# A reordered beginning of a fused attention and feed-forward layer, with the weight clipping on another engine and filler matrix products

**Profiler page.** How to read it: one execution, slowest core, us unless ns; L and a number is a source line. 1 busy time by engine, 2 the same in 40 slices (tenths; PEclk the granted TensorE clock), 3 DMA queues, 4 the chain that set the end, 5 groups by cost and what they waited for, 6 DMA issues and landing times.

```text
span 911.5 us, 13889 instructions
## 1 busy us (share of the span) xinstructions
PE 844.5 (93%) x4774; PEld 580.7 (64%) x4774; DVE 707.1 (78%) x1350; ACT 511.6 (56%) x921; POOL 678.8 (74%) x603
## 2 busy tenths in 40 slices
PE   6677888999999999999999999999999999999987
PEld 4344444577766667676766666676767666666666
DVE  4576865988889797979888897979788888975454
ACT  4244655665656565565666565655746565546521
POOL 2059785878878787978788787879787787789951
PEclk9767898999999999999999999999999999999999
DMA  6421041303131321313131312313131313110100
GB/s 197 104 60 45 12 117 26 83 23 106 44 107 45 94 58 43 103 25 103 32 105 45 108 44 65 87 32 102 30 102 40 106 45 83 45 47 1 47 24 24
DMA packets 51062, 59.39 MB, mean 65 GB/s; under 512 B 9552, under 2 KB 36496, under 8 KB 50928
## 3 DMA queue, kind: packets, MB, share of 16 engines
q1 hardware_dynamic: 49168, 57.23, 23.3%
q10 hardware_dynamic: 1824, 1.28, 0.7%
HBM read 21.25 MB, written 8.91 MB: 33 GB/s over the span
## 4 chain that ended last, share of the span: by engine, by line
PE 67%; DVE 17%; ACT 7%; POOL 4%; issue 2%; DMA 1%; SPq 0%; POOLq 0%; ACTq 0%
PE bST L1096 10%; PE bMX L1117 9%; PE bU L1080 8%; DVE shift L850 6%; PE bL L1071 3%; PE bGF L1201 3%; PE bGF L1202 3%; PE bGF L1181 3%; PE bGA L1151 3%; DVE hl L897 3%; PE bL L1201 3%; PE bU L1181 3%; PE bL L1202 3%; ACT E L660 2%; PE bGA L1146 2%; PE bL L1193 2%
## 5 line engine op out<-in xcount | busy, mean ns | idle before, releaser
L660 ACT ACTIVATE E<-bST 128x512 f32<-128x512 f32 x512 | 289.6, 596 | 265.4 <-PE bST L1096 263.8
L850 DVE TENSOR_REDUCE shift<-bMX 128x1 fp32r<-128x512 f32 x496 | 328.0, 678 | 84.2 <-PE bMX L1117 81.5
L576 POOL TENSOR_TENSOR esum<-esum,E 128x512 f32<-128x512 f32 x256 | 321.4, 1289 | 15.9 <-ACT E L660 15.8
L1096 PE MATMUL bST<-CQS,KS 106*128 106x512 f32 x512 | 220.0, 435 | 2.6 <-ACT E L660 2.4
L1117 PE MATMUL bMX<-KS,CQX 98*128 98x512 f32 x496 | 213.8, 437 | 7.4 <-DVE shift L850 3.2
L576 POOL TENSOR_TENSOR esum<-E 128x512 f32<-128x512 f32 x128 | 161.3, 1288 | 53.8 <-ACT E L660 53.8
L1096 PEld LDWEIGHTS bST<-CQS,KS 106*128 106x128 f32 x512 | 98.1, 192 | 73.0 <-issue 39.1
L1117 PEld LDWEIGHTS bMX<-KS,CQX 98*128 98x128 f32 x496 | 97.0, 196 | 36.8 <-DVE shift L850 14.4
L1080 PE MATMUL bU<-E,V 128*32 128x512 f32 x1024 | 118.4, 603 | 0.0
L580 POOL TENSOR_TENSOR hl<-w1nat,hh 128x512 fp32r<-128x512 f32 x32 | 41.1, 1285 | 48.8 <-ACT hh L766 48.8
L1080 PEld LDWEIGHTS bU<-E,V 128*32 128x32 f32 x1024 | 30.3, 111 | 70.7 <-issue 59.3
(11 more groups left out here) (220 smaller groups left out, 1508.0 us busy)
## 6 DMA issues: line engine op xcount, KB each, us to landing
KS<-gst SPq DMA_DIRECT2D x366, 64.0 KB, 4.9
xg<-in_L_attn_h_t SPq DMA_DIRECT2D x16, 512.0 KB, 4.5
x<-in_L_attn_h_t SPq DMA_DIRECT2D x16, 512.0 KB, 4.9
out<-w1nat SPq DMA_DIRECT2D x64, 128.0 KB, 3.8
CQS<-CQX SPq DMA_DIRECT2D x16, 192.0 KB, 2.5
KS<-gst ACTq DMA_DIRECT2D x18, 64.0 KB, 3.6
E<-in_L_attn_W_O SPq DMA_DIRECT2D x1, 1024.0 KB
w1nat<-in_L_ffn_W SPq DMA_DIRECT2D x1, 1024.0 KB, 8.2
```

The lines of the kernel that those rows point to most:

```text
L576: g.tensor_tensor(esum[:, j, :], first, E[:, (q + kt) % NE, j, :], ALU.add).then_inc(es_done, 1)
L660: a.activation(E[:, q % NE, j, :], ST[n % 2][:, :], ACT.Exp, scale=SCALE).then_inc(e_done, 1)
L850: v.reduce_max(shift[b % 2][:, m % NT, KM + m // NT:KM + m // NT + 1], mx_bank(b, m)[0][:, :], AX.X).then_inc(mx_done, 1)
L1096: mm(ST[n % 2][:, :], KS[st.par][:, gr * G + j, kt * P:(kt + 1) * P], CQS[st.par][:, :], start=True, stop=True).then_inc(st_full, 1)
```

**Old kernel.**

| what | value |
|---|---|
| time, median of 3 runs | 912.58 us (911.65 to 913.41) |
| profiled execution, time / span | 913.32 us / 911.5 us |
| busy PE / DVE / ACT / POOL | 93% / 78% / 56% / 74% |
| chain that ended last, share of PE | 67% |
| first score of step 0 / of step 1 | 65.3 us / about 120 us |
| PE busy 200 to 860 us, granted clock | 641.6 us, 1.00 |
| PE busy 30 to 100 us, granted clock | 50.3 us, 0.64 to 0.89 |

**Reference program.**

```python
x = x + attn(layernorm(x))      # c_q = h W_DQ, c_kv = h W_DKV; q, k, v from these latents, plus a shared
                                # rotary key h W_KR; softmax(q k^T / sqrt(160)) v; output product W_O
g1 = mean(|W1|); Wq1 = clip(round(W1 / (g1 + 1e-5)), -1, 1)      # W1 1024 x 256
g2 = mean(|W2|); Wq2 = clip(round(W2 / (g2 + 1e-5)), -1, 1)      # W2 256 x 1024
x = x + relu(layernorm(x) Wq1^T + b1) Wq2^T + b2
```

**Change tried.** Batch 1 is loaded into x2[0] in step -2 and has its statistics there; its normalized values go to xln as soon as batch 0's key rows have left that buffer. In step -2, G0 is made in bank U, not GA. The tables move X0, X1, K and G0 of steps -1 and 0 forward and V of step 0 back. The clip moves from GpSimd to VectorE, to slot 28 of step -1, and its scales from slot 14 to 20; battn's product moves to step 0. `keep_busy` issues products of the identity with itself that nobody reads: 8 before V and 10 before R in step -1, 10 before batch 1's first maximum in step 0. The key loads of step -1's G1 are all issued by SyncE.

```diff
-FIRST_A = {-1: {0: "G1", 2: "V", 5: "X0", 7: "X1", 10: "K", 16: "G0", 26: "R"},
-           0: {1: "G1", 3: "V", 14: "X0", 16: "X1", 18: "K", 22: "G0", 29: "R"}}
-FIRST_V = {-1: {"G1": (0, 1), "ln stats a": (1, 0), "ln stats b": (1, 1), "K": (11, 1),
-               "G0": (17, 0)},
-           0: {"G1": (1, 1), "ln stats a": (4, 0), "ln stats b": (4, 1), "K": (19, 1),
-               "LT0": (21, 0), "rec0": (22, 0), "back0": (22, 1), "G0": (23, 0), "un0": (24, 0)}}
-FIRST_S = {-1: {"ln a": 4, "ln b": 4}, 0: {"ln a": 11, "ln b": 12}}
+FIRST_A = {-1: {0: "G1", 1: "V", 3: "X0", 5: "X1", 8: "K", 14: "G0", 26: "R"},
+           0: {1: "G1", 6: "V", 9: "X0", 11: "X1", 14: "K", 18: "G0", 29: "R"}}
+FIRST_V = {-1: {"G1": (0, 1), "K": (9, 1), "G0": (15, 0)},
+           0: {"G1": (1, 1), "ln stats a": (4, 0), "ln stats b": (4, 1), "K": (15, 1), "G0": (19, 0), "LT0": (21, 0), "rec0": (22, 0),
+               "back0": (22, 1), "un0": (24, 0)}}
+FIRST_S = {-1: {"ln a": 1, "ln b": 1}, 0: {"ln a": 7, "ln b": 8}}
...
-        SCALE_AT, TURN_AT = 14, 4
+        SCALE_AT, CLIP_AT, TURN_AT = 20, 28, 4
...
+            sp.dma_start(x2[0][:, :, :], x[1].rearrange("(t p) d -> p t d", p=P)).then_inc(x1_in, 16)
...
-                        sp.dma_start(xln[:, :, :], x[1].rearrange("(t p) d -> p t d", p=P)).then_inc(x_in, 16)
...
-            def clip():
-
-                pool.wait_ge(scale_done, 2)
-                for i, w in enumerate((w1n, *w2n)):
-                    k = min(i, 1)
-                    g.tensor_scalar(w, w, grec[:, k:k + 1], -1.0, ALU.mult, ALU.max).then_inc(clip_done, 1)
-                    pool.wait_ge(clip_done, 2 * i + 1)
-                    g.tensor_scalar(w, w, 1.0, MAGIC, ALU.min, ALU.add).then_inc(clip_done, 1)
-
...
-                    if s == -1 and n == G_AT["pow"]:
-                        clip()
...
-                    a.activation(gst[gr][:, 0, :], GA[:, :], ACT.Identity, bias=bG[:, gr:gr + 1]).then_inc(gh_done, 1)
+                    a.activation(gst[gr][:, 0, :], (U if s == -2 else GA)[:, :], ACT.Identity, bias=bG[:, gr:gr + 1]).then_inc(gh_done, 1)
...
+            def clip():
+
+                dve.wait_ge(scale_done, 2)
+                v.tensor_scalar(w1n, w1n, grec[:, 0:1], -1.0, ALU.mult, ALU.max).then_inc(clip_done, 1)
+                for w in w2n:
+                    v.tensor_scalar(w, w, grec[:, 1:2], -1.0, ALU.mult, ALU.max).then_inc(clip_done, 1)
+                dve.wait_ge(clip_done, 1)
+                v.tensor_scalar(w1n, w1n, 1.0, MAGIC, ALU.min, ALU.add).then_inc(clip_done, 1)
+                dve.wait_ge(clip_done, 3)
+                for w in w2n:
+                    v.tensor_scalar(w, w, 1.0, MAGIC, ALU.min, ALU.add).then_inc(clip_done, 1)
...
-                    if s == -1 and n == 28:
+                    if s == -1 and n == CLIP_AT:
+                        clip()
+                    if s == 0 and n == 4:
                         output_weights(1)
...
                         if s == -2 and task == "G0":
                             output_weights(0)
+                            dve.wait_ge(x1_in, 16)
+                            ln_stats(x2[0], 0, 1, range(NT), True)
...
+            def keep_busy(bk, times):
+
+                for i in range(times):
+                    mm(bk[:, 0:P], ident[:, :], ident[:, :], start=True, stop=True)
...
+                        if s == -1 and task == "V":
+                            keep_busy(L, 8)
+                        if s == -1 and task == "R":
+                            pe.wait_ge(m_done, 1)
+                            keep_busy(ST[1], 10)
                         pe_a_task(st, task, a_index(st, task))
...
                     for b, m in maxima(st, n):
+                        if b == 1 and m == 0:
+                            keep_busy(U, 10)
```

More of the change, by code:

```diff
@@ L260, in layer_kernel @@
         x_in = sem("x_in")
+        x1_in = sem("x1_in")
         xln_done = sem("xln_done")
@@ L264, in layer_kernel @@
         kh_done = sem("kh_done")
+        t2_done = sem("t2_done")
         gh_done = sem("gh_done")
@@ L466, in step @@
                     key_rows(p, 1)
-                    keys(p, 1, s > -1)
+                    keys(p, 1)
                     sp.dma_start(CQS[p][0:3 * DC, :].bitcast(F32), CQX[p][0:3 * DC, :].bitcast(F32)).then_inc(cqs_in, 16)
@@ L473, in step @@
                     sp.dma_start(gscr[st.par].rearrange("a h s -> h a s"), grow[DC:DC + H, :, :].bitcast(F32)).then_inc(g_sent, 16)
+                    if -2 < s < NB - 3:
+                        sp.wait_ge(g_sent, (s + 3) * 16)
+                        sp.dma_start(xln[:, :, :], x[s + 3].rearrange("(t p) d -> p t d", p=P)).then_inc(x_in, 16)
                 if st.ffn:
@@ L486, in step @@
                         key_rows(st.par, 0)
-                    if -2 < s < NB - 3:
-                        sp.dma_start(xln[:, :, :], x[s + 3].rearrange("(t p) d -> p t d", p=P)).then_inc(x_in, 16)
                 if st.ffn:
@@ L493, in step @@
                 if st.sm:
+                    if s == 0:
+                        sp.wait_ge(xln_done, 2)
                     if s == 1:
@@ L677, in step @@
                                     latent_weights()
-                                if task == "K":
+                                if task == "G0":
                                     output_weights(0)
-                                if task == "G0":
                                     first_keys(st, task, 0)
@@ L683, in step @@
                             if s == -1:
-                                if task == "G1":
-                                    first_keys(st, task, 0)
                                 if task == "X1":
@@ L700, in normalize @@
                 act.wait_ge(nm_done[0], s + 3)
+                src = x2[0] if s == -1 else xln
+                if s == -1:
+                    act.wait_ge(g_sent, 16)
                 for t in (2 * i, 2 * i + 1):
-                    last = a.activation(xln[:, t, :], xln[:, t, :], ACT.Identity, bias=nmr[:, 0, t:t + 1],
+                    last = a.activation(xln[:, t, :], src[:, t, :], ACT.Identity, bias=nmr[:, 0, t:t + 1],
                                         scale=rstd[:, 0, t:t + 1])
@@ L877, in dve_task @@
                         if task == "ln stats a":
-                            dve.wait_ge(x_in, (s + 3) * 16)
+                            dve.wait_ge(x_in, max(s + 2, 1) * 16)
                             ln_stats(xln, 0, s + 2, (0, 1), False)
@@ L922, in dve_a_task @@
                     v.scalar_tensor_tensor(T2[0:W, :], GA[W:2 * W, :], bkc[W:2 * W, 0:1], T2[W:2 * W, :].bitcast(F32),
-                                           ALU.add, ALU.subtract)
+                                           ALU.add, ALU.subtract).then_inc(t2_done, 1)
                     dve.wait_ge(kh_done, (s + 2) * 3 + 2)
@@ L933, in dve_a_task @@
                     dve.wait_ge(gh_done, (s + 1) * 2 + 2 if gr else (s + 2) * 2 + 1)
-                    v.scalar_tensor_tensor(gst[gr][:, 1, :], GA[:, :], bG[:, gr:gr + 1], gst[gr][:, 0, :].bitcast(F32),
+                    v.scalar_tensor_tensor(gst[gr][:, 1, :], (U if s == -2 else GA)[:, :], bG[:, gr:gr + 1], gst[gr][:, 0, :].bitcast(F32),
                                            ALU.add, ALU.subtract).then_inc(ga_free, 1)
@@ L1044, in inner_weights @@
                 if n % 2 == 0 and 0 <= i < 8:
-                    pe.wait_ge(clip_done, 2 if i < 4 else 6)
+                    pe.wait_ge(clip_done, 4 if i < 4 else 6)
                     wait(pe, turn_done, i)
@@ L1130, in step @@
                         inner_sums()
-                    if s == -1 and n == 28:
+                    if s == 0 and n == 3:
                         pe.wait_ge(scale_done, 1)
@@ L1139, in pe_a_task @@
             def pe_a_task(st, task, n):
-                wait(pe, ga_free, n)
+                if st.s != -2 or task != "G0":
+                    wait(pe, ga_free, n)
                 if task[0] == "X":
@@ L1155, in pe_a_task @@
                         pe.wait_ge(bg_done, 1)
-                    c = H + int(task[1]) * P
-                    mm(GA[:, :], A1[:, c:c + P], T2[:, :], start=True, stop=False)
-                    last = mm(GA[:, :], A2[:, c:c + P], T2[:, :], start=False, stop=True)
+                        pe.wait_ge(t2_done, 1)
+                    c, bk = H + int(task[1]) * P, U if st.s == -2 else GA
+                    mm(bk[:, :], A1[:, c:c + P], T2[:, :], start=True, stop=False)
+                    last = mm(bk[:, :], A2[:, c:c + P], T2[:, :], start=False, stop=True)
                 elif task == "V":
```

**Predicted.** Before the steady steps a chain of hand-overs bounds the kernel, after them TensorE at full clock. 912.6 - 7 (step -1) - 7 (step 0: 5 stall, 5 clock, less 3) = 898.6 us; predicted 898.5, range 891 to 905.

**After the run.** Faster: a run takes 1.3% less time than it did.

The changed kernel takes 901.39 us (median of 4 runs, 899.3 to 903.54) against 913.0 us (911.65 to 915.14) for the kernel before. The ratio is 0.9871, with a 95% interval of 0.9837 to 0.9904. The profiled execution took 902.69 us, its span is 900.9 us.

A forecast was written before the change was run, and what follows sets the result against it.

The forecast's parts named there:

- Step -1 gains 7 us: Step -1: batch 1 loaded and normalized earlier, first scores at about 58 us instead of 65.3 us, 7 us gained.
- 5 us of stall removed in step 0: Step 0: moving the clip off GpSimd ends the wait for batch 2's normalization, 5 us gained.
- 5 us from a higher clock: Step 0: TensorE, at 0.66 of its clock in 70 to 80 us, stands less and clocks higher, 5 us gained.
- 3 us given back to the clip and the fillers: Step 0: VectorE's clip passes and the filler products cost 3 us, leaving 7 us net there.
- the bound: VectorE: six clip passes over 8,192 elements cost at most about 10 us, by the maximum's 0.68 us for 512.
- The strongest way to the other side: VectorE's clip delays 10 us, clock stays half, 28 products add 10 us: about 916 us; chance of slower 0.04.

**Why the prediction was right or wrong.**

The forecast was 898.5 us, between 891 and 905; 901.39 us was measured against 913.0 us. The direction and the size were right; two of the four terms of the sum, and the way in which they were added, were not. That the total fell into the range is in part luck: the clock's 5 us did not show, the fillers alone cost 2.8 of the 3 us allowed for them and the clip together, and moving the clip gave more than the 5 us of its stall, 6.0 us by itself.

The main cause of the gain is that the clipping of the feed-forward weights left GpSimd. With the clip put back there and everything else of the change kept, the kernel took 915.58 us; the clip moved alone took 907.75 us against 913.72 us of the kernel before in the same runs; the new order alone took 915.61 us. The order pays once the clip is away: both without the identity products took 899.03 us, 8.7 us less than the clip alone. Clip and order together gain 14.7 us, alone they gain 6.0 us and lose 2.6 us (915.61 against 913.02 us). "The order" is all of the change but the clip's move and the identity products; its parts were not taken apart.

- *Step -1 gains 7 us.* The forecast had the first score at about 58 us by loading and normalizing batch 1 earlier; it came at 57.78 us instead of 65.26 us. The term was right as a moment. As a gain it was conditional, which the sum did not say: with the clip on GpSimd the first score was as early, 57.7 us with the order alone, and the end came later than before. Batch 2's factors then came at 84.21 us against 87.10 us, 2.9 us earlier and not 7.5 us, and ScalarE reached the wait with 8 exponentials done instead of 12. TensorE stood for the clip as well: 5.28 us for the clipped W1, which it turns in step 0, against 0.61 us before. An early start in front of a wait whose end hardly moves only lengthens the wait.
- *5 us of stall removed in step 0.* Right mechanism, too small a size. With the clip moved alone ScalarE no longer stood for batch 2's factors (4.59 us idle before) and normalized batch 2 4.3 us earlier (83.05 against 87.33 us), which is the forecast stall. Step 1's first products came 7.9 us earlier in that trace, and the median time fell by 6.0 us. The further 3.6 us were missed. A second effect of the same stall lies there: GpSimd's sums piled up behind the clip and ran one behind the other, and a VectorE copy of 1,024 elements per partition took 6.24 us beside them, on the chain of waits. It took 1.01 us with the clip moved alone and 0.69 us in the changed kernel. That the copy makes up the 3.6 us is argued from the traces; no run changed it alone.
- *5 us from a higher clock.* This step failed. The granted clock from 70 to 80 us did rise, from 0.66 to 1.00 of 2.4 GHz, but no gain from it shows. With the 28 identity products added alone that clock rose as well, and the kernel took 913.34 us, as before. The changed kernel without them had a clock of 0.99 and 1.00 from 60 to 80 us and took 899.03 us. And the shortest step 0 of all, 48.4 us from its first score to step 1's first products, was that of the clip moved alone, at a mean clock of 0.87 over this stretch (0.59 from 60 to 80 us, 0.99 from 80 to 110 us); the changed kernel took 51.8 us for it at 0.93. A TensorE that is 9.3 of 10 us busy was read as the limit, while step 0 waited for GpSimd. No run kept the new order and the clip on VectorE at the old clock, 0.83 over the 55.7 us of step 0 in the kernel before, so that a small gain from the clock is not ruled out.
- *3 us given back to the clip and the fillers.* The size was right for one of the two, and probably too small for both. The identity products cost 2.8 us in the trace up to step 1's first products (899.03 us without them against 901.39 us in the medians, whose intervals overlap). They were put where TensorE would stand, but without them R, the product ahead of the first score, began at 54.75 us instead of 56.52 us, and with them VectorE stood 2.10 us ahead of batch 1's first maximum. The clip's passes have a price too: without the identity products they hold the chain of waits for 4.9 us (54.60 to 59.46 us). How much of that is lost time no run shows. Their durations add up to 5.3 us and not to 10 us (the row of 0.68 us for 512 elements gives 10.9 us for 8,192): 1.27 us for 2,048 elements per partition is 1.6 elements per ns, while the maximum from which the bound was worked out, another operation and from PSUM, does 512 elements in 0.68 us, 0.75 per ns. The Trainium skill (VectorE: DVE Perf Modes, "Mode 2×_2P — use both read ports for one tensor") has two results per cycle for a float32 operation with one tensor input in SBUF, and none of this for a source in PSUM; the trace agrees, 1.6 against 0.75 elements per ns.
- *The sum.* Step 0 gave 3.9 us and not 7 us (from 55.7 us to 51.8 us), and the first two terms were added as if each stood for itself. They are two ends of one wait.

The strongest way to the other side, with the clip's delay on VectorE, half the clock and the fillers adding to 916 us, did not come. The clip on VectorE does stand ahead of batch 1's maxima and batch 2's statistics, but for 4.9 us and not 10 us; the clock did not stay at half; and the 28 products, 8.0 us on the chain of waits (1.79, 3.95 and 2.23 us), delayed step 1 by 2.8 us.

What remains open: the changed kernel's step 0 is still 3.4 us longer than that of the clip moved alone; without the fillers 2.0 us of that are left. In the changed kernel's trace TensorE stands 2.69 us at 83 to 86 us behind ScalarE, which has K's four copies in a row there. That this is the cause was not tried. Open too is why the run with the clip moved alone kept only 3.9 us of its 7.9 us to the end of its trace (907.6 against 911.5 us of span).

**What to carry to other kernels.**

Before the gain of an earlier start is counted, look for the next wait on the way whose end does not move with it; here it was the clipped weights and a normalization factor behind 29 us of clipping in GpSimd's program, and until that went, 7.5 us of earlier scores were worth less than nothing. Work on a side engine has two prices: what stands behind it in its own order, and the backlog that runs densely afterwards and can hold another engine's memory access. A kernel with filler products for the clock is worth a trial without them: here a clock of 1.00 instead of 0.66 bought nothing while GpSimd set the pace, and fillers of 3.95 us in a stall of 1.94 us delayed what came next.

**What the runs showed of the hardware.**

- A VectorE copy from SBUF to SBUF (128 x 1024, float32) took 0.69 us with GpSimd idle, and 6.24 us (6.09 us in the run with the fillers alone) when it started amid eight GpSimd adds of 1.24 us in a row. It ended 0.55 us after the last of them, so it was kept out for the rest of the row and not for one add. With the clip moved alone it started amid the last of three adds, took 1.01 us and again ended 0.54 us after the row. VectorE's maxima, which read PSUM, ran in the same row at their usual 0.69 us. The Trainium skill (SBUF — State Buffer, "SBUF: two separate sides") describes a port pair shared by VectorE and GpSimd as an exclusive lock for a whole instruction. The traces agree that one waits wholly for the other; here the wait lasted over five instructions.
- The same pass over 2,048 float32 elements per partition, one tensor input and two operations, took 7.17 us on GpSimd and 1.27 us on VectorE, a factor of 5.6.
- The granted clock came back without fillers: in the changed kernel without them it was 0.50 from 50 to 60 us, with TensorE busy 7.4 of 10 us, and 0.99 from 60 to 70 us, with TensorE busy 7.7 of 10 us.
